# A decoder layer on one core: GpSimd in place of VectorE splits the score maxima of a slot into high part and rest

### What is the reference?

```python
q, k, v = heads(ln(x) @ W_q), heads(lat @ W_uk), heads(lat @ W_uv)   # lat = layernorm(ln(x) @ W_dkv)
scores = einsum('bhqd,bhkd->bhqk', rope(q), rope(k)) / sqrt(8)
attn = softmax(where(causal, scores, -inf))                # needs the maximum of every row
x = x + (attn @ v) @ W_o
x = x + xattn(ln(x), ctx)                                  # 8 heads of 64, softmax over 32
xq = fp4_quant_dequant(ln(x))                              # scale per 16: max|x| / 6
h = silu(xq @ w_gate.T) * (xq @ w_up.T)
out = x + fp4_quant_dequant(h) @ w_down.T
```

### What does the change do?

`max_high` and `max_low`, the cast of the 128 x 16 maxima and the subtraction, are issued by GpSimd instead of VectorE, at the same ticks of its own order of work and with the same waits. Within a tick they come first, as before. For slot 0 they stand ahead of the loop over ticks.

```diff
@@ gpsimd
+            def max_high(n):
+
+                wait(pool, "rmax_d", 12 * (n + 1))
+                wait(pool, "nrows_mm", n)
+                g.tensor_copy(nparts[:, :, :, 0, :], rmax[:, :, :, :]).then_inc(s["nhigh_d"], 1)
+
+            def max_low(n):
+
+                wait(pool, "nhigh_d", n + 1)
+                g.tensor_tensor(nparts[:, :, :, 1, :], rmax[:, :, :, :], nparts[:, :, :, 0, :], ALU.subtract)\
+                    .then_inc(s["nlow_d"], 1)
...
+            max_high(0)
+            max_low(0)
             for tick in range(START, END):
+                for n, i in due_slots["parts"].get(tick, ()):
+                    if n > 0:
+                        (max_high, max_low)[i](n)
                 for k, step in due_rows.get(tick, ()):
                     row(k, step)
@@ vector
-            def max_high(n):
-                dve.wait_ge(s["rmax_d"], 12 * (n + 1))
-
-                wait(dve, "nrows_mm", n)
-                v.tensor_copy(nparts[:, :, :, 0, :], rmax[:, :, :, :]).then_inc(s["nhigh_d"], 1)
-
-            def max_low(n):
-                dve.wait_ge(s["nhigh_d"], n + 1)
-                v.tensor_tensor(nparts[:, :, :, 1, :], rmax[:, :, :, :], nparts[:, :, :, 0, :], ALU.subtract)\
-                    .then_inc(s["nlow_d"], 1)
...
-            max_high(0)
-            max_low(0)
             for tick in range(START, END):
-                for n, i in due_slots["parts"].get(tick, ()):
-                    if n > 0:
-                        (max_high, max_low)[i](n)
```

### What did one profiled run look like?

The page is one execution under the profiler, slowest core; times in us unless marked ns, Lnnn a source line. Parts: engine busy times, 40 slices in busy tenths (PEclk is TensorE's granted clock), DMA queues, the critical chain, the costliest instruction groups (busy, mean ns, idle before and its releaser), DMA issues.

```text
span 355.1 us, 6518 instructions
## 1 busy us (share of the span) xinstructions
PE 262.0 (74%) x1790; PEld 135.5 (38%) x1790; DVE 286.5 (81%) x1137; ACT 175.4 (49%) x327; POOL 194.6 (55%) x374
## 2 busy tenths in 40 slices
PE   1530487798889668777868797999888878866774
PEld 0320142245343233435434353454543443544353
DVE  5550986668897785898899999899999685898982
ACT  5340055487765764552656556455655642432311
POOL 5300014555835654463468766556766864878672
PEclk9995555569998996896998989889999998989956
DMA  7029800026040143021000450040000000000001
GB/s 207 19 84 232 189 1 1 3 96 175 4 90 3 48 157 65 3 61 32 1 2 23 154 103 8 2 97 10 2 10 0 26 0 9 7 1 10 1 0 37
DMA packets 20836, 17.50 MB, mean 49 GB/s; under 512 B 1921, under 2 KB 20225, under 8 KB 20801
## 3 DMA queue, kind: packets, MB, share of 16 engines
q1 hardware_dynamic: 20272, 16.50, 18.5%
q10 hardware_dynamic: 528, 0.59, 0.7%
HBM read 9.62 MB, written 7.34 MB: 48 GB/s over the span
## 4 chain that ended last, share of the span: by engine, by line
DVE 35%; PE 31%; issue 15%; POOL 8%; ACT 5%; DMA 3%; SPq 1%; POOLq 0%; DVEq 0%; ACTq 0%
DVE summed L861 6%; PE mxp L1136 5%; PE pvp L1171 4%; DVE space L753 3%; PE st L1160 3%; PE mxp L1069 3%; POOL rstd L454 2%; DVE space L786 2%; DVE space L775 2%; POOL space L468 2%; DVE space L781 2%; PE misc L1242 2%; DVE rmax L861 2%; DVE stats L739 2%; PE misc L1226 2%
## 5 line engine op out<-in xcount | busy, mean ns | idle before, releaser
L861 DVE CUSTOM_DVE_ANT_0 summed<-mxp,causal 128x512 bf16<-128x512 f32 (+3 forms) x256 | 114.2, 479 | 23.1 <-PE mxp L1136 22.6
L649 ACT ACTIVATE probs<-st 128x1024 f32<-128x1024 f32 (+1 forms) x96 | 84.0, 875 | 19.8 <-PE st L1160 19.6
L1136 PE MATMUL mxp<-ks,qs 48*128 48x512 bf16 (+3 forms) x256 | 39.2, 343 | 39.2 <-DVE rmax L861 25.3
L461 POOL TENSOR_SCALAR_AFFINE_SELECT probs<-probs 128x256 f32<-128x256 f32 x128 | 48.3, 414 | 20.5 <-ACT probs L649 20.5
L1171 PE MATMUL pvp<-probs,va 128*32 128x128 f32 (+3 forms) x512 | 47.9, 470 | 0.0
L561 ACT ACTIVATE space<-misc 128x128 f32<-128x128 f32 (+3 forms) x78 | 24.1, 327 | 42.8 <-PE misc L1235 16.1
L1160 PE MATMUL st<-qs,ks 50*128 50x512 bf16 (+3 forms) x256 | 38.0, 336 | 4.8 <-ACT probs L649 3.6
L1136 PEld LDWEIGHTS mxp<-ks,qs 48*128 48x128 bf16 x256 | 11.4, 97 | 59.4 <-DVE rmax L861 30.4
L468 POOL TENSOR_TENSOR space<-space 128x128 f32<-128x128 f32 (+2 forms) x33 | 25.1, 761 | 14.5 <-DVE space L786 14.5
L449 POOL TENSOR_SCALAR var<-mv 128x1 f32<-128x1 f32 (+1 forms) x36 | 8.4, 237 | 39.9 <-DVE mv L746 39.7
L454 POOL TENSOR_TENSOR rstd<-var,halfneg 128x1 f32<-128x1 f32 (+1 forms) x36 | 24.4, 680 | 2.5
(11 more groups left out here) (196 smaller groups left out, 563.1 us busy)
## 6 DMA issues: line engine op xcount, KB each, us to landing
parts_dram<-parts SPq DMA_DIRECT2D x8, 384.0 KB, 2.6
qs<-parts_dram SPq DMA_DIRECT2D x16, 192.0 KB, 3.9
ks<-parts_dram SPq DMA_DIRECT2D x16, 192.0 KB, 4.2
parts_dram<-parts SPq DMA_DIRECT2D x8, 256.0 KB, 2.9
xin<-in_x SPq DMA_DIRECT2D x4, 256.0 KB, 5.9
parts_dram<-parts SPq DMA_DIRECT2D x8, 128.0 KB, 3.0
out<-outr SPq DMA_DIRECT2D x16, 64.0 KB, 1.6
qs<-nrows SPq DMA_DIRECT2D x32, 4.0 KB
```

The source lines that it names most:

```text
L461: last = g.affine_select(out=m, in_=m, compare_op=ALU.is_ge, fill=0.0, base=0, pattern=[[0, 2], [1, P]], channel_multiplier=-1)
L649: nc.scalar.activation(probs[n % 2][:, 2 * pair:2 * pair + 2, 512 * k:512 * k + w], st2[:, :].rearrange("p (h q) -> p h q", h=2)[:, :, 0:w ...
L861: last = v.tensor_tensor_reduce(out=summed[:, m % 2, e * w:(e + 1) * w], in0=mxp[m % 3][:, e * w:(e + 1) * w], in1=causal[:, S - w:S], sca ...
L1136: last = mm(units[r][:, e * w:(e + 1) * w], qs[rows, c, i * P:(i + 1) * P], ks[rows, c, 0:w], start=True, stop=True)
```

### What were the times without the change?

| what | value |
|---|---|
| median of 3 runs | 357.11 us (353.5 to 358.14) |
| span of the profiled execution | 355.1 us |
| TensorE matmuls busy | 262.0 us (74%) |
| VectorE busy | 286.5 us (81%) |
| ScalarE busy | 175.4 us (49%) |
| GpSimd busy | 194.6 us (55%) |
| mean granted TensorE clock | 0.848 |
| chain that ended last | VectorE 35%, TensorE 31%, issue 15%, GpSimd 8%, ScalarE 5%, DMA 3% |

### What did the forecast say?

The prediction took VectorE's chain to set the end. Per slot 1.0 + 0.2 - 0.1 = 1.1 us, 12 us over 11 slots, plus 2 us for the first five: 357.1 + 14 = 371 us, between 361 and 379.

### What happened to the run time?

The edit cost 8.4% of the run time.

The kernel takes 384.61 us (median of 4 runs, 381.57 to 387.49) against 356.72 us before, measured beside it: a ratio of 1.084, 95% interval 1.077 to 1.090. It is slower by 28 us. The ratios and their intervals leave out executions that took over 1.5% longer than the fastest of their kernel, the medians take in all, so the two can differ a little. The prediction had the direction; the time lies above its range.

A forecast was written before the change was run, and what follows sets the result against it.

The forecast's parts named there:

- the freed VectorE time: Cast and subtraction taken off VectorE, 0.33 us a slot; at most 0.1 us of it counted as gained.
- the split would wait for the normalisation of the hidden rows: In GpSimd's queue, the split starts only after the normalisation, which waits for VectorE's reciprocal and runs 258.43 to 259.22 us.
- The lateness of the transposes: On TensorE, the row transposes get the low part near 259.8 us instead of starting at 257.95: 1.9 us late.
- VectorE's idle time: VectorE's first maximum over the next score matmuls begins near 260.85 instead of 259.86 us: 1.0 us idle a slot.
- The sum for the eleven late slots: Over the 11 slots with row work around them: 1.0 + 0.2 - 0.1 = 1.1 us a slot, 12 us.
- the term for the first five slots: GpSimd waits of another kind in front of the split, a variance or the rest of a rope part: 2 us.
- The variance that it named: A GpSimd wait in front of the split in the first five slots, within the 2 us taken for them.
- The way to not slower: TensorE and ScalarE catch up, VectorE's stall shrinks to 0.3 us a slot, freed 0.33 us pays: 357 us; within 2%: 0.16.

### Why the prediction had the direction right and the size wrong

The main cause: the split moved into a queue in which it stands behind steps that wait for VectorE steps due later, so the row maxima reach TensorE late, and TensorE, working in order, lets VectorE wait. The change took 384.6 us against 356.7 before. With the split on GpSimd, but ahead of those steps, the kernel took 359.6 us against 355.3 before. With the split left on VectorE and TensorE made to wait for GpSimd's place, it took 379.1. The Trainium skill, page "PSUM — Partial Sum Buffer", section "Engine vs sequencer instructions", calls the queues of ScalarE, VectorE and GpSimd strict first in, first out; the trace agrees: in slot 3 the two operations of the split, 0.42 us together, stood behind 2.54 us of rounding (GpSimd's part in quantising the feed-forward weights) and its wait for VectorE.

- That the freed VectorE time is worth next to nothing (0.33 us a slot, at most 0.1 counted) was right. From the block maxima of the hidden rows to GpSimd's normalisation it was 1.14 us with the subtraction on VectorE in between (257.29 to 258.43) and 1.14 us without (283.80 to 284.94). With the split on GpSimd, but early, the last two full slots took 14.6 us each, as before, and that kernel even stayed some 4 us above the kernel before: not a gain but a small loss.
- That the split would wait for the normalisation of the hidden rows, and through it for a reciprocal, was right. The lateness of the transposes was put at 1.9 us. In both kernels VectorE takes block maxima of the hidden rows just ahead, first the row before, then the row after:

```profile
257.29 0.52 DVE L759 TENSOR_REDUCE scaleh<-space 128x22 f32<-128x352 f32 x1
```

```profile
283.80 0.52 DVE L776 TENSOR_REDUCE scaleh<-space 128x22 f32<-128x352 f32 x1
```

The transposes start 0.66 us behind its start before (257.95) and 2.42 us behind it after (286.22), so they are 1.8 us late. VectorE's idle time was put at 1.0 us and is 0.74.
- The sum for the eleven late slots, 12 us, was near: with GpSimd splitting only for slots 5 to 15 the kernel lost 13.8 us, 1.25 us a slot on average against the 1.1 forecast. Part of that is luck. In the profiled execution of the change slot 5 loses nothing and slots 6 to 15 lose between 0.6 and 3.3 us each, and the forecast reasoned from one that looks like the last ones. Slot 8 loses 3.3: the variance of the next batch's rows stands ahead of its split too, a wait that the prediction gave only to the first five slots, and TensorE sat idle for 4.36 us.
- The step that failed is the term for the first five slots: a variance and the rest of a rope part in front of the split, taken as 2 us without being followed through the queue. With GpSimd splitting only for slots 1 to 4 the kernel lost 13.0 us. The step that it left out was the rounding of the feed-forward weights. It is due ahead of slot 3's split, waits for a VectorE step due behind it, and takes 2.54 us itself; slot 3 alone on GpSimd cost 4.8 us. The variance that it named was under-sized too: in slot 4 the variance of the next batch's rows waits for moments that VectorE computes behind the old place of the split, and TensorE idled 2.49 us for it. Its transposes fell back by another 4.6 us, of which the run with slot 3 alone on GpSimd shows 2.4 as an after-effect of slot 3 (3.75 us late there, 6.12 in slot 4). With GpSimd splitting in every slot, but in slots 3 and 4 ahead of these two waits, the kernel took 375.5 us instead of 384.6. These lines of the timeline after are slot 4:

```profile
108.87 0.23 POOL L449 TENSOR_SCALAR var<-mv 128x4 f32<-128x4 f32 x1 [0.65 <-DVE mv L763]
...
110.19 0.20 POOL L469 CAST nparts<-rmax 128x16 bf16<-128x16 f32 x1
...
110.75 0.39 PE L1146 MATMUL mxp<-identb,nparts 128*8 128x128 bf16 x4 [2.49 <-POOL nparts L474]
```

- The granted clock was no term of the sum. Behind the pause of 3.83 us in slot 3 TensorE ran at 0.50, which is 1.2 GHz, and 32 matmuls took 1.93 us instead of 1.08. The Trainium skill, page "TensorE: Matmul & The Clock Gate", section "HAM oscillation — how this bites in real kernels", tells of pauses for data that leave the next stretch of matmuls at the low clock; the trace agrees in slot 3. Slot 11 of the change took 17.0 us at a mean clock of 0.80, the same slot 15.0 us at 1.00 with only the wait added. In the profiled executions TensorE's busy time was 262.0 us before, 276.6 with the change and 262.4 with only the wait added, and the spans were 355.1, 385.0 and 373.0 us. So the added wait by itself gave 18 of the 30 us between the first two spans; the other 12 came with 14 us more TensorE busy time, and no run says how much of them is the clock. The mean granted clock of a whole execution says nothing here: around slots 0 and 1 the records say 0.50 before and 1.00 with the change, yet the transposes took 0.59 us in both.
- The way to not slower, that the queues catch up and the freed time pays, did not come about: the loss of slots 1 to 4 alone was still there at the end, 13.0 us.

What stays open: why the early split on GpSimd remains some 4 us above the kernel before (1.8 to 5.2 by the interval of the ratio). Its profiled execution took 362.9 us, 3.3 above that kernel's median, so what it shows need not be what the others lose. It loses 1.2 us in slot 3, where the cast took 1.23 us instead of 0.20 beside a VectorE operation, and 3.6 between slots 6 and 7, where it had the low clock for longer (0.60 and 0.51 in two windows of 9 and 10 us, against 1.00 and 0.57 in two of 9 and 8 us before); no run held the clock fixed.

### What carries over to other kernels?

When a step moves to another engine, list what stands ahead of it in that engine's queue at every one of its places, set-up phases and changes of batch included, and for each such step ask whether it waits for something that the old engine does later: the moved step inherits that wait. The engine's busy share (55% here) says nothing of this. Placing the step right behind its own input, with no change of the work, left some 4 of the 28 us; and time freed on an engine is only time gained if it did not lie in a wait before.

### What did the runs show of the hardware?

A small operation of GpSimd or VectorE can be held up until a long one of the other engine has ended. With the split early on GpSimd, one cast of 128x16 took 1.23 us instead of 0.20, beside a VectorE operation on 128x1120; it ended 0.06 us after it:

```profile
86.86 1.31 DVE L807 SCALAR_TENSOR_TENSOR space<-space 128x1120 f32<-128x1120 f32 x1
87.00 1.23 POOL L473 CAST nparts<-rmax 128x16 bf16<-128x16 f32 x1 [0.22 <-DVE rmax L882]
```

In the kernel before it was the other way round, with the subtraction of 128x16 on VectorE at 1.25 us instead of 0.17:

```profile
123.88 1.26 POOL L293 TENSOR_TENSOR turned<-turned 128x512 f32<-128x512 f32 x1 [0.54 <-DVE turned L801]
123.92 1.25 DVE L875 TENSOR_TENSOR nparts<-rmax,nparts 128x16 bf16<-128x16 f32 x1
```

The Trainium skill, page "SBUF — State Buffer", section "SBUF: two separate sides", describes a port pair that the two engines share as an exclusive lock for a whole instruction; both pairs of rows agree with it. Not every pair of operations meets so: in the kernel before, VectorE's first maximum of slot 3 took 0.69 us within GpSimd's rounding of 2.58 us, and took 0.69 us too with GpSimd idle in the kernel after. On the small operations themselves GpSimd was hardly slower: 0.20 and 0.22 us against VectorE's 0.17 and 0.17.
